# Layer 3's maximum row: added by VectorE while scores move to SBUF in one batch, by a 128-row product in the other

### What is the reference?

```python
qkv = jnp.einsum('bchw,oc->bohw', xn, qkv_w) + qkv_b[None, :, None, None]   # xn: group norm of x
q, k, v = (to_seq(t) for t in jnp.split(qkv, 3, axis=1))
sim = jnp.einsum('bic,bjc->bij', q, k) * scale
attn = jax.nn.softmax(sim, axis=-1)
out = jnp.einsum('bij,bjc->bic', attn, v)
return einsum('bchw,oc->bohw', out_as_image, out_w) + out_b + x
```

### What was edited?

1. For unit (3,1,0), which `SHIFTED` names, the picks are dropped: a `B` tile is the two score products alone. A new step `spread`, once, after `top`, brings the maximum row to all 128 partitions of a PSUM tile with two products, and ScalarE copies it to the new tile `MB` in SBUF. VectorE then moves each score tile from PSUM to its slot of `P`, adding `MB`; ScalarE's exponential reads that slot and writes it in place. The waits for a free slot of `P` move to VectorE; TensorE, GpSimd and VectorE wait for the exponential by a semaphore of its own (`shifted_exp`).
2. For layer 3 of batch 0 the picks use all 128 rows of `MR` and of a wider `pick` (two blocks of 128 columns, each with one row of ones). Layer 1 keeps 64 rows.
3. `zeros` becomes a slice of `MB`.
4. `ORDER` is another string from its 13th letter on, with one more `T` for `spread`.

```diff
+SHIFTED = ((3, 1),)
...
+            if (L, b) in SHIFTED:
+                steps["T"] += [("spread", L, b)]
...
-        pick = sb("max_picker", [128, 128], F32R)
+        pick = sb("max_picker", [128, 2, C], F32R)
...
+        MB = sb("max_on_all_rows", [128, N])
+        zeros = MB[:, 0:NKV]
...
+                    if s in shift_no:
+                        wait_read(act, s)
+                        nc.scalar.activation(P[:, n % NP, :], P[:, n % NP, :], ACT.Exp,
+                                             scale=SCALE[L]).then_inc(shifted_exp, 1)
+                        continue
...
+                elif kind == "spread":
+                    wait_tile(act, s)
...
+                    nc.scalar.activation(MB[:, :], slot(s), ACT.Identity).then_inc(read_act, 1)
...
+                elif s in shift_no:
+                    n = b_no[s]
+                    wait_tile(dve, s)
+                    wait_read(dve, ("spread", L, b))
+                    wait_probs_free(dve, s)
+                    nc.vector.tensor_tensor(P[:, n % NP, :], slot(s), MB[:, :], ALU.add).then_inc(read_dve, 1)
...
-                            nc.tensor.matmul(slot(s)[:, h], FB[b][:, 128 * t:128 * (t + 1)], FA[b][:, h],
-                                             start=True, stop=False)
-                    if L in (1, 3):
+                            mm = nc.tensor.matmul(slot(s)[:, h], FB[b][:, 128 * t:128 * (t + 1)], FA[b][:, h],
+                                                  start=True, stop=s in shift_no)
+                    if L in (1, 3) and s not in shift_no:
...
-                            rows = slice(WIDE * i, WIDE * i + WIDE)
-                            mm = nc.tensor.matmul(slot(s)[:, h], pick[rows, :], MR[b][rows, :], start=False, stop=True)
+                            rows = slice(WIDE * i, WIDE * i + WIDE) if L == 1 else slice(0, 128)
+                            mm = nc.tensor.matmul(slot(s)[:, h], pick[rows, i, :], MR[b][rows, :], start=False, stop=True)
+                    full(s, mm)
+                elif kind == "spread":
+                    pe.wait_ge(cleared, 13)
+                    pe.wait_ge(maxrows_in[b], max_count(L, b, 0))
+                    for i, h in enumerate(halves):
+                        mm = nc.tensor.matmul(slot(s)[:, h], pick[:, i, :], MR[b][:, :], start=True, stop=True)
                     full(s, mm)
```

More of the change, by code:

```diff
@@ L93 @@
 ORDER = (
[L94 to L103, removed]
+    "NNVAAAAANANAVAAATAAABABABABABAAPTABAPBAABAPBABABAP"
+    "TAABBPPABAPBABBABPABBPABPTPBABPABAPBAPBABAPBTPBABP"
+    "BABPBAPPVABEAEBBPBEBPBAANNTVABPABAPBABAPBAPAABBPTA"
+    "BAPBABAPPBAAPPABAPPABPABPABAPTPBAAPPBAPBAPPBBPPETB"
+    "PPBBEPBBNBPPBNBBPNNBPPPBABABAPAVAPPAAEAETNEBBABAPA"
+    "BBABANNBAPABAPATPAAVBBPABABPABBABABETPPPEPBEBPBEYB"
+    "EPPNPPNBPBPNNPBPAAAPPAPAPABPPAPPEAVETNBNBPPNNNBAAP"
+    "APAABAAPAPAPTAPAPVAABBABABABPTPBBBBBBPPPBBBBBPEPPP"
+    "EEYPEBENPPNBNNBAAAPAPPAABAAPPTVPETBBPBBBBPPPBBPPPP"
+    "PPPEEPPPPPEPPP"
 )
@@ L165, in last_reader @@
         kind, L = s[0], s[1]
+        if kind == "B" and s[1:3] in SHIFTED:
+            return "dve"
+        if kind == "spread":
+            return "act"
         if kind in ("A", "norm", "den", "bcast", "q", "k") or (kind, L) in (("v", 0), ("y", 2)):
@@ L183, in attention_layers @@
     b_no = number(("B",))
+    shift_no = {s: n for n, s in enumerate([s for s in b_no if s[1:3] in SHIFTED])}
+    spread_no = number(("spread",))
     b_order = list(b_no)
@@ L282, in attention_layers @@
         xsum = sb("x_sums", [C, B])
-        zeros = sb("zeros", [128, NKV])
+        MB = sb("max_on_all_rows", [128, N])
+        zeros = MB[:, 0:NKV]
         ps = ctx.enter_context(nc.psum_tensor("products", [128, RING, N], F32))
@@ L304, in attention_layers @@
         pv_done = sem("pv_done")
+        shifted_exp = sem("shifted_exp")
         den_acc = sem("den_acc")
@@ L381, in attention_layers, with wait_probs, wait_probs_free @@
         halves = (slice(0, HALF), slice(HALF, N))
+        def wait_probs(eng, s):
+            if s in shift_no:
+                eng.wait_ge(shifted_exp, shift_no[s] + 1)
+            else:
+                wait_read(eng, s)
+        def wait_probs_free(eng, s):
+            n = b_no[s]
+            if n >= NP:
+                p = b_order[n - NP]
+                eng.wait_ge(pv_done, pv_done_at[p])
+                q = ("PV1", *p[1:4], max(p[4], 1), 0)
+                if q in den_no:
+                    eng.wait_ge(den_acc, den_no[q])
         def sum_exps(engine, eng, s):
             n = b_no[("B", *s[1:5])]
-            wait_read(eng, ("B", *s[1:5]))
+            wait_probs(eng, ("B", *s[1:5]))
             if s[4] == 1:
@@ L442, in _ @@
                 nc.gpsimd.memset(MR[b][:, :].bitcast(F32), 0.0).then_inc(cleared, 1)
-            nc.gpsimd.memset(pick[:, :].bitcast(F32), 0.0).then_inc(cleared, 1)
+            nc.gpsimd.memset(pick[:, :, :].bitcast(F32), 0.0).then_inc(cleared, 1)
             pool.wait_ge(cleared, 9)
@@ L448, in _ @@
                 pool.wait_ge(cleared, 11 + a)
-                nc.gpsimd.memset(pick[WIDE * a:WIDE * a + 1, :].bitcast(F32), 1.0).then_inc(cleared, 1)
+                nc.gpsimd.memset(pick[WIDE * a:WIDE * a + 1, a, :].bitcast(F32), 1.0).then_inc(cleared, 1)
             for s in plan:
@@ L531, in _ @@
                     n = b_no[s]
-                    wait_tile(act, s)
[L533 to L538, removed]
-                    nc.scalar.activation(P[:, n % NP, :], slot(s), ACT.Exp, scale=SCALE[L]).then_inc(read_act, 1)
+                    if s in shift_no:
+                        wait_read(act, s)
+                        nc.scalar.activation(P[:, n % NP, :], P[:, n % NP, :], ACT.Exp,
+                                             scale=SCALE[L]).then_inc(shifted_exp, 1)
+                        continue
+                    wait_tile(act, s)
+                    wait_probs_free(act, s)
+                    nc.scalar.activation(P[:, n % NP, :], slot(s), ACT.Exp, scale=SCALE[L]).then_inc(read_act, 1)
+                elif kind == "spread":
+                    wait_tile(act, s)
+                    if spread_no[s]:
+                        wait_read(act, [q for q in shift_no if plan.index(q) < plan.index(s)][-1])
+                    nc.scalar.activation(MB[:, :], slot(s), ACT.Identity).then_inc(read_act, 1)
                 elif kind == "oh":
@@ L591, in link @@
                 dve.wait_ge(dve_chain, links[0])
-            nc.vector.memset(zeros[:, :], 0.0).then_inc(zeroed, 1)
+            nc.vector.memset(zeros, 0.0).then_inc(zeroed, 1)
             nc.vector.memset(eps[:, 0:1], EPS)
@@ L810, in _ @@
             for i in range(WARMUP):
-                nc.tensor.matmul(slot(jobs[0])[:, 0:NKV], zeros[:, 0:128], zeros[:, :], start=True, stop=True)
+                nc.tensor.matmul(slot(jobs[0])[:, 0:NKV], zeros[:, 0:128], zeros, start=True, stop=True)
             for s in plan:
@@ L817, in _ @@
                         wait_read(pe, jobs[job[following] - RING])
-                    nc.tensor.matmul(slot(following)[:, 0:NKV], zeros[:, 0:128], zeros[:, :], start=True, stop=True)
+                    nc.tensor.matmul(slot(following)[:, 0:NKV], zeros[:, 0:128], zeros, start=True, stop=True)
                     continue
@@ L964, in _ @@
                         q, h = ("B", L, b, g, t0), halves[s[5]]
-                        wait_read(pe, q)
+                        wait_probs(pe, q)
                         mm = nc.tensor.matmul(acc[:, h], V13[b][:, t0, :], P[:, b_no[q] % NP, h],
```

1 line of the change is left out of this document (added).

### What did one profiled run look like?

How to read it: one execution, slowest core, us unless ns; L and a number is a source line. 1 busy time by engine, 2 the same in 40 slices (tenths; PEclk the granted TensorE clock), 3 DMA queues, 4 the chain that set the end, 5 groups by cost and what they waited for, 6 DMA issues and landing times.

```text
span 367.6 us, 4597 instructions
## 1 busy us (share of the span) xinstructions
PE 339.6 (92%) x1766; PEld 147.7 (40%) x1766; DVE 246.5 (67%) x325; ACT 192.3 (52%) x235; POOL 52.0 (14%) x37
## 2 busy tenths in 40 slices
PE   8888989899899996899999999979999999999995
PEld 5343223333434442344343445534443343643441
DVE  2889796778889857498867437986981153890543
ACT  4454678877673477736556535237147725214310
POOL 5000000000006600000000425003210021005700
PEclk9885899999999999899999999999999999999999
DMA  7000000000000000000000000000000000000101
GB/s 295 30 0 2 0 3 1 0 2 0 2 0 2 0 0 2 2 2 2 0 4 0 2 0 0 2 0 1 3 2 4 0 0 2 0 0 2 57 0 57
DMA packets 1436, 4.43 MB, mean 12 GB/s; under 512 B 168, under 2 KB 520, under 8 KB 1288
## 3 DMA queue, kind: packets, MB, share of 16 engines
q1 hardware_dynamic: 1416, 4.15, 3.0%
HBM read 2.99 MB, written 1.05 MB: 11 GB/s over the span
## 4 chain that ended last, share of the span: by engine, by line
PE 74%; DVE 17%; ACT 4%; issue 4%; DVEq 0%; ACTq 0%
PE attn_acc L966 13%; PE attn_acc L960 11%; DVE neg_max L666 7%; PE products L933 7%; PE products L929 6%; PE products L918 5%; PE products L845 4%; PE products L879 4%; PE products L849 4%; PE products L857 3%; PE products L892 3%; PE products L941 2%; PE products L1015 2%; DVE neg_max L669 2%; ACT probs L539 2%
## 5 line engine op out<-in xcount | busy, mean ns | idle before, releaser
L539 ACT ACTIVATE probs<-products 128x1024 f32<-128x1024 f32 x128 | 126.9, 1025 | 86.2 <-PE products L941 50.1
L666 DVE TENSOR_REDUCE neg_max<-products 128x2 f32<-128x1024 f32 x64 | 75.9, 1219 | 14.8 <-PE products L879 14.4
L966 PE MATMUL attn_acc<-probs,v 128*128 128x512 f32 x128 | 64.0, 614 | 0.1
L960 PE MATMUL attn_acc<-probs,v 128*32 128x512 f32 x384 | 50.3, 612 | 0.1
L393 POOL TENSOR_TENSOR prob_sum<-prob_sum,probs 128x1024 f32<-128x1024 f32 x16 | 37.7, 2358 | 66.4 <-ACT probs L539 65.8
L669 DVE TENSOR_REDUCE neg_max<-products 128x1 f32<-128x1024 f32 x32 | 37.8, 1219 | 8.6 <-PE products L884 6.6
L393 POOL TENSOR_TENSOR prob_sum<-probs 128x1024 f32<-128x1024 f32 x4 | 9.4, 2360 | 229.9 <-ACT probs L539 229.9
L663 DVE TENSOR_REDUCE neg_max<-products 128x4 f32<-128x1024 f32 x32 | 37.7, 1219 | 4.1 <-PE products L892 3.6
L933 PE MATMUL products<-rows_a,rows_b 128*128 128x512 f32 x64 | 31.3, 611 | 0.5 <-ACT v L518 0.3
L966 PEld LDWEIGHTS attn_acc<-probs,v 128*128 128x128 f32 x128 | 21.8, 189 | 20.9 <-issue 17.1
L684 DVE RECIPROCAL recips<-products 128x128 f32<-128x128 f32 x10 | 9.6, 956 | 21.7 <-PE products L986 21.6
(11 more groups left out here) (140 smaller groups left out, 388.1 us busy)
## 6 DMA issues: line engine op xcount, KB each, us to landing
w<-w_rest SPq DMA_DIRECT2D x1, 1236.5 KB, 7.6
x<-x SPq DMA_DIRECT2D x2, 512.0 KB, 4.6
tmp<-row_selector SPq DMA_DIRECT2D x1, 512.0 KB, 8.4
y<-x SPq DMA_DIRECT2D x1, 512.0 KB, 2.6
y<-x SPq DMA_DIRECT2D x2, 256.0 KB, 2.0
w<-w_first SPq DMA_DIRECT2D x1, 147.0 KB, 2.2
rounded_a<-max_rows SPq DMA_DIRECT2D x8, 4.0 KB
max_half_rows<-max_rows SPq DMA_DIRECT2D x4, 4.0 KB
```

The source lines that it names most:

```text
L539: nc.scalar.activation(P[:, n % NP, :], slot(s), ACT.Exp, scale=SCALE[L]).then_inc(read_act, 1)
L666: nc.vector.tensor_reduce(out=m[:, 2 * t:2 * t + 2], in_=slot(s).rearrange("p (a n) -> p a n", a=2), op=ALU.max, axis=AX.X, negate=True).t ...
L960: mm = nc.tensor.matmul(acc[32 * j:32 * j + 32, h], lhs, P[:, b_no[q] % NP, halves[a]], start=t0 == 0 if L == 0 else t0 % 2 == 0, stop=t0 ...
L966: mm = nc.tensor.matmul(acc[:, h], V13[b][:, t0, :], P[:, b_no[q] % NP, h], start=t0 == first, stop=t0 == last)
```

### How long did it take before?

| | |
|---|---|
| time, median of 3 runs | 370.57 us (369.66 to 370.78) |
| time of the profiled execution | 369.77 us |
| its span, first to last instruction | 367.6 us |
| TensorE busy | 339.6 us, 92% of the span |
| VectorE busy | 246.5 us, 67% |
| ScalarE busy | 192.3 us, 52% |
| GpSimd busy | 52.0 us, 14% |
| mean granted TensorE clock | 0.97 of full speed |

### What happened to the run time?

New time over old: 0.9913, so faster.

The changed kernel took 366.88 us (median of 4 runs, 366.37 to 366.99) against 370.12 (369.37 to 370.78): a ratio of 0.9913, 95% interval 0.9891 to 0.9935. Forecast were 366.4 us, 363.0 to 369.8, and faster. Twelve more executions of the same kernel gave 0.9958 (0.9930 to 0.9987). Medians and ratios here leave out executions that took over 1.5% longer than the fastest of the same kernel. So the last unit is also measured by itself, from a fixed mark to the end of the span.

The account below looks back on a forecast made before the run. TensorE was taken to bound the last unit. Profiled 369.77 - 4.76 (picks) + 1.3 (order in front of the first tile) = 366.3 us, moved a tenth up to 366.4; range 363.0 to 369.8.

Parts of the forecast that it names:

- What bounds the last unit: Last unit, 328.44 to 363.08 us: TensorE without a break, so each us of its work removed comes off the end.
- The picks, -4.76: Last unit: eight tiles each lose a 0.62 us pick pair, -4.96, and `bcast` of batch 0 gives back 0.20.
- The order in front of the first tile, +1.3: From batch 1's last norm: new order with `v`, `PV`, `den`, `spread` behind `top` starts the first `B` tile at 329.75, not 328.44.
- VectorE and ScalarE: Behind the last unit's tiles: adds 1.22 us, exponentials 1.06, residual 1.28, all hidden; smallest slack 0.6 us.
- the hop: Last unit: scores pass through VectorE before ScalarE; hidden by six `B` tiles, otherwise 1.3 us, once.
- 128 rows, booked at 0: Batch 0's picks: a pair 0.46 instead of 0.62 us between full-row products; booked 0, bounds -0.6 and +0.4.
- The order before 300 us, 0 plus or minus 2: Ahead of 300 us: same steps with neighbours swapped, taken as 0, 2 us allowed either way.
- a sign that it is wrong: The start of batch 1's norm differing by over 2 us, which would be the early order.
- The order by itself: Rival, chance 0.17: better neighbours early recover up to 2 to 4 us of idle TensorE; 362.5 to 364.8 us.
- Lateness: Rival, chance 0.18: `spread` waits, longer idle time before `q`, or an early loss adds 2 to 5 us; 368.3 to 372.
- The collision: Rival, chance 0.10: VectorE's last-unit adds take 3.20 us beside GpSimd's sums, +6.5 us, 372.9 us.

Follow-up runs that it names:

- experiment 1: Changed kernel without `spread` and the handover to VectorE: new order, last unit keeps its picks, on 128 rows; 369.68 us, 1.0014 to the kernel before.
- experiment 6: Changed kernel with batch 0 of layer 3 also handed to VectorE, with a second `spread`; 370.71 us, 1.0006 to the kernel before.
- experiment 2: Changed kernel's dropped picks, `spread` and VectorE adds, but in the old order; 368.25 us, 0.9956 to the kernel before.
- experiment 7: Changed kernel with the products of `v` put back ahead of layer 3's `A` tiles of batch 1; 369.45 us, 0.9955 to the kernel before.
- experiment 4: Kernel before with the new order alone, without `spread`, picks on 64 rows everywhere; 372.50 us, 1.0065 to the kernel before.
- the old front: Changed kernel with the old order up to `y` of layer 2, batch 1; 367.26 us (0.9918 to the kernel before), again 367.83 (0.9949).
- the repeat: Changed kernel run again unchanged, twelve executions in a later job; 369.31 us, 0.9958 to the kernel before.
- experiment 8: Changed kernel, but ScalarE first copies score tiles to SBUF, so VectorE adds two SBUF tiles; 375.56 us, 1.0172 to the kernel before.

### Why was the prediction right, point by point?

- *What bounds the last unit.* Right: experiment 1 takes the dropped picks back, and with them goes all that was gained behind the mark (3.2 us lost, 3.06 gained). In experiment 6, where TensorE also waits for others, dropped picks gained nothing.
- *The picks, -4.76.* Measured 29.64 - 34.64 = -5.00; tiles of 1.717 us, no picks. The 0.24 beyond the forecast are mostly a shift over the border: the turn from the products of `den` to full tiles lay in the first tile (1.91 us instead of 1.72), and now lies ahead of it, in `spread`.
- *The order in front of the first tile, +1.3.* Mis-sized. From the tile after the norm to the first tile of the last unit it was 328.44 - 305.41 = 23.03 and became 330.81 - 305.87 = 24.94: +1.9, 0.6 more than booked. Of that, 0.25 lie ahead of the first maximum (316.06 - 303.10 = 12.96 us behind the mark, where 315.35 - 302.64 = 12.71 was worked out), 0.07 among the maxima, 0.15 between `top` and `v` (0.25, booked at 0.1), and 0.10 in `v` (1.88, not 1.78). `spread` with its turn of weights is as booked, 0.67 against 0.5 + 0.15. No row stood behind the 0.15 itself; the turn had been in the kernel before too, as the 0.19 in its first tile. The idle time ahead of `q` was 1.39 us (forecast 1.5). `spread` did not wait: it came 3.5 us after `top`, and experiments 2 and 7 show that the row takes 2.31. Together -5.00 + 1.9 = -3.1, against -3.46 forecast.
- *VectorE and ScalarE.* Adds 1.22, exponentials 1.06 us, GpSimd done 18.2 us after the first tile (forecast 18.2), the residual 1.28. All as forecast; the hop is hidden. That it needs hiding is shown by experiment 2, where it costs a wait of 0.78 (1.3 was worked out).
- *128 rows, booked at 0.* As far as it is measured, small. Experiments 4 and 1 have the same order, and of TensorE's work they differ in the rows of the picks alone: from the mark to the first tile of the last unit they take 329.76 - 302.65 = 27.11 and 329.74 - 302.79 = 26.95 us, 0.16 less with 128 rows, which is what the prediction gives for one pair and about the least that can be told; ahead of the mark there is no gain. Where picks stay in the last unit, 128 rows are worth more: 1.5 us behind the mark in eleven tiles, eight of them in the last unit.
- *The order before 300 us, 0 plus or minus 2.* The profile had +0.46 there, and no order explains it (303.18 with the old front, 302.65 and 302.79 with the new). But the groups of executions lie 3 us apart, more than the bound. In the profile of the repeat the mark stands at 305.01, 2.4 us later than in the kernel before, which the prediction names as a sign that it is wrong. That the time was met is in part luck: the first four executions all fell into the lower group, of the twelve later ones three did. The mean of all sixteen, 368.2, lies in the range but 1.8 above the forecast.
- *Rivals.* The order by itself gains nothing (experiment 4). Lateness took 0.6 us, not 2. The collision did not occur, and experiment 8 shows that it would have made the kernel slower, as worked out: 3.25 us per add against the 3.20 used, and without the low clock some 6.1 us against 6.5.

### What carries over to other kernels?

Moving an addition from TensorE to an engine with slack paid where TensorE's records stand without a gap, 3.2 us in the last unit; the same edit in the unit before, where they don't, lost some 2. An order and an edit have to be judged together: this order alone costs 1.6 us, the edit with the old order gives 2.2 of the 3.1. Before VectorE is given work beside GpSimd, count its SBUF inputs (3.25 us with two, 1.22 with one), and beside products on all rows let small helper products have all rows too (a pair took 0.46 us instead of 0.62).

### What did the hardware show that was not expected?

Sixteen executions of the changed kernel fall into two groups, 365.9 to 367.0 and 368.9 to 370.0 us; the kernel before had 369.1 to 370.4 and 370.9 to 371.6 in the same job. In the two profiles of the changed kernel nothing differs up to 39 us; then the granted clock, 0.5 (1.2 GHz) since 27 us in both, rises, in the repeat some 3 us later. Windows of 10 us, the first profile and its repeat:

```profile
40.00:50.00 10.00, 9.08 (x57) 3.05 (x57) 9.48 (x10) 6.37 (x8) 0.00 (x0) 1.00 0.00 1
```

```profile
40.00:50.00 10.00, 8.90 (x48) 3.03 (x52) 8.26 (x8) 5.73 (x7) 0.00 (x0) 0.83 0.00 1
```

In the repeat the granted clock of these 10 us is 0.83 instead of 1.00, TensorE issues 48 products instead of 57, and VectorE gets 1.2 us less done. VectorE's first residual of layer 1 (line 766) starts at 139.4 us in the repeat and at 137.9 in the first: 1.5 us late. That is half of it. Each profile has one more stretch of low clock, not at the same place; windows of the first, then of the repeat:

```profile
155.00:160.00 5.00, 4.86 (x43) 2.23 (x43) 4.84 (x5) 2.07 (x4) 0.00 (x0) 1.00 0.00 0
244.00:249.00 5.00, 5.00 (x10) 2.38 (x9) 2.85 (x16) 2.22 (x3) 0.00 (x0) 0.66 0.01 2
```

```profile
155.00:160.00 5.00, 4.27 (x25) 1.95 (x24) 3.60 (x4) 2.01 (x2) 0.00 (x0) 0.66 0.00 0
244.00:249.00 5.00, 3.18 (x11) 1.75 (x11) 4.05 (x21) 1.82 (x3) 0.00 (x0) 1.00 0.00 0
```

Behind the one at 156 us the repeat is 3.0 us late (line 774 at 213.63 against 210.65); behind the one at 245 us, which only the first has, it is 1.9 late (the mark, 305.01 against 303.10); behind the mark both take 61.9. So a difference in the low clock cost 1.1 to 1.5 us each time, and it matters in which step the clock is low. That the two groups of the sixteen come from these stretches is argued from one profile of each; the other fourteen have none. Why the clock falls or rises at another time in one execution than in another no run here shows.

And GpSimd's sums were lengthened by VectorE's two-input adds as much as the reverse: 3.26 and 3.25 us, from 9.86 / 4 = 2.47 and 1.22.
